# A flat edge-attention loop: bodies of four edge slots with eight gather buffers, in place of eight slots with four buffers

## What was changed

A body has four edge slots in place of eight, and there are eight gather buffers in place of four, so the buffered slots stay 32. An iteration of the flat loop has eight bodies in place of four. `MAIN`, the most bodies of a tile, becomes 16 in place of 8, and `ALL_BODIES`, the width of the tables that VectorE computes ahead of the loop (`past` is `ALL_BODIES` x 25), becomes 424 in place of 212. Every use of `R` and `SETS` in the functions above follows. TensorE sums 5 terms per body in place of 9, and carry, state store and the small operations come once per four slots.

```diff
--- before.py
+++ after.py
@@ -691,8 +691,8 @@
-R = 8
-SETS = 4
+R = 4
+SETS = 8
 SLOTS = 64
 MAIN = SLOTS // R
```

## The program it belongs to

```python
def _L0_gnn_ref(nfeat, attn_bias, Wq, Wk, Wv, Wo, src, dst):
    HEADS = 8; HEAD_DIM = 32; SCALING = HEAD_DIM ** (-0.5)
    n = nfeat.shape[0]
    q = (nfeat @ Wq.T).reshape(n, HEADS, HEAD_DIM) / SCALING
    k = (nfeat @ Wk.T).reshape(n, HEADS, HEAD_DIM)
    v = (nfeat @ Wv.T).reshape(n, HEADS, HEAD_DIM)
    attn = jnp.einsum('ehd,ehd->eh', k[src], q[dst])
    attn = attn + attn_bias
    m = jax.ops.segment_max(attn, dst, num_segments=n)
    a = jnp.exp(attn - m[dst])
    s = jax.ops.segment_sum(a, dst, num_segments=n)
    a = a / s[dst]
    out = jax.ops.segment_sum(v[src] * a[:, :, None], dst, num_segments=n)
    return out.reshape(n, FEAT) @ Wo.T
...
x = x + _L0_gnn_ref(_layernorm(x, axis=-1), edge_attr_8, L0_gnn_Wq, L0_gnn_Wk, L0_gnn_Wv, L0_gnn_Wo, src, dst)
```

## Baseline

| what | value |
|---|---|
| median of three runs | 6141.64 us |
| the profiled execution's own time | 6142.86 us |
| its span | 6141.3 us |
| granted TensorE clock, mean over the span | 0.822 |
| TensorE matmul busy | 3907.1 us (64%) |
| VectorE busy | 2617.9 us (43%) |
| ScalarE busy | 1354.4 us (22%) |
| GpSimd busy | 1086.1 us (18%) |
| software DMA queue (the gathers) | 83440 packets, 265.92 MB |
| bodies in the attention loop | 116 (each with 8 gathers: 928) |

### One profiled run, no edit

One profiled execution on the slowest core, in us unless ns is written; L12 is line 12 of the kernel. 1 busy time (PEld: TensorE's weight loads), 2 busy tenths in 40 slices (PEclk: granted clock), 3 DMA queues, 4 the chain that ended last, 5 costly groups with the idle time before them and its releaser, 6 DMA issues. The chain is left out here.

```text
span 6141.3 us, 58554 instructions
## 1 busy us (share of the span) xinstructions
PE 3907.1 (64%) x18927; PEld 3150.9 (51%) x18927; DVE 2617.9 (43%) x3350; ACT 1354.4 (22%) x2799; POOL 1086.1 (18%) x1159
## 2 busy tenths in 40 slices
PE   1042444444444459973777619998399559689999
PEld 1021333333333347752776607776288448567777
DVE  8724555555566431115777532112466420321111
ACT  0000111111111123220444403333055200022222
POOL 0025555555555300020000030000000000000000
PEclk9985777777777769985888858999599779789999
DMA  0034555555555320011333341000344344300000
GB/s 3 11 118 133 153 170 169 172 175 173 170 171 174 112 90 13 16 29 38 129 129 165 135 121 41 13 9 22 84 140 135 103 163 169 100 27 9 9 9 9
DMA packets 296943, 584.35 MB, mean 95 GB/s; under 512 B 76086, under 2 KB 206796, under 8 KB 286764
## 3 DMA queue, kind: packets, MB, share of 16 engines
q0 software_dynamic: 83440, 265.92, 14.9%
q1 hardware_dynamic: 199036, 235.65, 11.3%
q10 hardware_dynamic: 14400, 81.93, 4.0%
HBM read 435.91 MB, written 147.47 MB: 95 GB/s over the span
## 5 line engine op out<-in xcount | busy, mean ns | idle before, releaser
L1115 PE MATMUL gnn_p_msg<-gnn_msg,gnn_ident 128*128 128x264 f32 x2088 | 662.1, 486 | 941.4 <-issue 779.2
L1115 PEld LDWEIGHTS gnn_p_msg<-gnn_msg,gnn_ident 128*128 128x128 f32 x2088 | 502.0, 246 | 1101.5 <-issue 806.2
L1059 POOL DMA_INDIRECT gnn_got<-kv,gnn_index x928 | 877.6, 946 | 632.8 <-DVE gnn_msg L1174 361.5
L663 DVE SCALAR_TENSOR_TENSOR ffn_acc<-ffn_pC,ffn_gates,ffn_acc 128x256 f32<-128x256 f32 x550 | 244.9, 480 | 1249.7 <-PE ffn_pC L547 1249.7
L547 PE MATMUL ffn_pC<-ffn_wc,ffn_h 128*128 128x256 f32 x3000 | 697.1, 392 | 13.0 <-DVE ffn_acc L652 13.0
L517 PE MATMUL ffn_pA<-ffn_all_xT,ffn_wa 128*128 x2400 | 671.9, 436 | 5.6 <-ACT ffn_h L467 5.6
L547 PEld LDWEIGHTS ffn_pC<-ffn_wc,ffn_h 128*128 128x128 f32 x3000 | 590.3, 197 | 106.1 <-DVE ffn_acc L652 20.8
L517 PEld LDWEIGHTS ffn_pA<-ffn_all_xT,ffn_wa 128*128 128x128 f32 x2400 | 460.0, 192 | 199.0 <-issue 10.7
L467 ACT ACTIVATE ffn_h<-ffn_pA,ffn_hb 128x256 f32<-128x256 f32 (+1 forms) x560 | 294.9, 528 | 835.6 <-PE ffn_pA L517 835.6
L1542 PE MATMUL tables_p_pair<-tables_spread,tables_hot 128*128 128x100 f32 x3328 | 408.7, 290 | 5.4 <-DVE tables_hot L1516 5.4
L1542 PEld LDWEIGHTS tables_p_pair<-tables_spread,tables_hot 128*128 128x128 f32 x3328 | 406.5, 206 | 10.6 <-DVE tables_hot L1516 10.6
(11 more groups left out here) (302 smaller groups left out, 3738.6 us busy)
## 6 DMA issues: line engine op xcount, KB each, us to landing
weight_table<-tables_weight_slab SPq DMA_DIRECT2D x13, 3200.0 KB, 9.2
count_table<-tables_count_row SPq DMA_DIRECT2D x13, 3200.0 KB, 10.2
gnn_slab<-weight_table ACTq DMA_DIRECT2D x25, 1600.0 KB
gnn_cell<-count_table ACTq DMA_DIRECT2D x50, 576.0 KB, 3.7
ffn_x<-x SPq DMA_DIRECT2D x30, 640.0 KB
state<-gnn_out SPq DMA_DIRECT2D x116, 136.0 KB
gnn_got<-kv,gnn_index POOLq DMA_INDIRECT x928
gnn_cell<-count_table ACTq DMA_DIRECT2D x25, 448.0 KB, 3.3
```

What stands on the lines that cost most here:

```text
L1059: pool.indirect_dma_start(out=got[k][:, r, :], out_offset=None, in_=kv_dram, in_offset=rows_at(index[k][:, r:r + 1])).then_inc(gathered[k] ...
L1115: last = nc.tensor.matmul(p_msg[v][:, 0:MSG], ident[:], msg[v][:, r].rearrange("p h d -> p (h d)"), start=(r == 0), stop=(r == R))
```

## Timing with the edit

The edit saved 2.0% of the run time.

The changed kernel takes 6026.59 us (median of eight runs, 6019.11 to 6035.35), beside 6147.74 us (eight runs, 6135.81 to 6167.76) for the kernel before on the same chip. The ratio is 0.9803, with a 95% interval of 0.9788 to 0.9819: about 121 us, or 2.0%, faster. The profiled execution has a span of 6030.3 us, against 6141.3 us before.

The account below looks back on a forecast made before the run. The prediction took GpSimd's gather bursts and VectorE's stalls, blocking each other by turns, to bound the attention loop. Loop 1520 to 1310 us, plan plus 12: 6141 - 210 + 12 = about 5945 us, range 5790 to 6200.

Parts of the forecast that it names:

- VectorE and GpSimd block each other by turns: Attention loop before the change: VectorE stands still 12.67 us before line 1180, then GpSimd waits 8.88 us for a buffer.
- the "remote" wait: VectorE's 12.67 us stall before line 1180, whose cause the trace calls only "remote"; taken to be tied to the gather burst.
- the second half of the turn: GpSimd's wait for VectorE to release a gather buffer, 8.88 us before; forecast to shrink from 9 to about 5.5 us.
- The time of a body: Attention loop: 13.2 us per eight-slot body before; 5.8 to 6.4 us per half body forecast, loop 1310 us against 1520.
- a burst of 16 us and one wait for a release in four bodies: Loop, VectorE still stalling after some 16 us: four bodies cost 20 + 5.5 = 25.5 us, 6.4 each, 1400 us in all.
- bursts of seven buffers: Loop, GpSimd's gather bursts growing to seven buffers: 35 + 5.3 = 40.3 us, 5.8 us a body, 1270 us in all.
- 5.3 us for VectorE's own work: VectorE's need per half body in the loop: large operations halve to about 1.15 us each, small ones stay.
- The rival: Loop: VectorE stalls 12.67 us per 24 gathers; half body 7.4 us, 220 take 1630, total near 6260; chance of slower 0.18.
- Bodies and plan: Loop: 216 to 224 bodies, some 875 gathers. Plan ahead of it: four large VectorE operations double, 5.7 us more each, costing 12.

## Looking back

### Why the prediction was right in direction and its gain too large

The prediction was 5945 us with a range of 5790 to 6200, and faster with a chance of 0.78. The kernel took 6026.59 us against 6147.74, a gain of 121 us where 197 were forecast.

**The main cause of the gain.** It has two parts. First, tiles are padded to a multiple of four slots and not of eight. With the old padding put back into the changed kernel, 928 gathers in place of 896, its ratio to the kernel before rose from 0.9803 to 0.9909: 65 us of the 121, give or take some 14. Second, at equal padding, bodies of four slots with eight buffers gained the other 56 us. There VectorE waits less for TensorE's sum: in the changed kernel its idle time before the carried term (line 1180) is 181 us and not 519, a gain of which 106 us more busy time and 111 us more of other gaps took back almost two thirds. The signal for a sum comes less late, a median of 5.0 us in place of 16.2.

**That VectorE and GpSimd block each other by turns: right for the kernel before.** Seven of eight gathers left out, with all of VectorE's and TensorE's work kept, removed every wait before line 1180 and brought a body from 13.16 to 8.60 us. The prediction took the "remote" wait to belong to a burst of gathers, and it does: 29 of the 34 late signals come within 2.3 us of the start of the 24th gather of an unbroken run. In the changed kernel the second half of the turn is gone, as GpSimd waits for no release.

**What the stall is: left open in the prediction, now better known.** It is TensorE's late semaphore increment, a median of 16.2 us late in 34 sums of the kernel before, and of 5.0 us in 58 sums after. It depends on three things.

- It needs GpSimd's indirect DMAs, whatever they carry: with rows of 36 bytes in place of 2048 for seven of eight, 33 GB/s in place of 171, the time stayed at 6158.5 us beside 6155.4.
- It shrinks with shorter runs of gathers: with two buffers in place of four and still nine products to a sum, the runs are mostly of 8 or 16 gathers and not of 24, and the delay is 8.8 us.
- It shrinks with fewer products in the sum: with two in place of nine, under runs of mostly 32 gathers, the 27 increments that the trace has come within 0.7 us, and VectorE waits 2.6 us in all before line 1180.

The change shortens both, the sum from nine products to five and the runs from 24 gathers to at most 12 after the first. How much of the step from 16.2 to 5.0 us each of the two makes was not separated. As ScalarE's instructions were delayed too (262 us of idle time, 245 of it with no releaser, before one line in the run with two products), the delay is not TensorE's alone.

**The time of a body: the term that was mis-sized.** The prediction took 210 us off the loop, 1520 to 1310 us. The loop gained 121.7 us and took 1391.9, 224 bodies at 6.24 us. The 1310 us lay between two cases: a burst of 16 us and one wait for a release in four bodies (6.4 us a body, 1400 us), and bursts of seven buffers (5.8 us, 1270 us). The first comes close to the measured time, but by luck. In both cases GpSimd's gathers plus one wait for a released buffer set the pace. In the changed kernel GpSimd never waits for a release, and stands still 238.5 us for an index instead, while VectorE never waits for a gathered row; so VectorE's own chain sets the pace. Per body it is busy 4.55 us, the small gaps are 1.06 us (237.1 / 224), and the wait before line 1180 is 0.81 us (180.5 / 224): 6.4 us with some overlap. The prediction's 5.3 us for VectorE's own work was 0.3 too low, and the unbroken runs of 16 and of 28 gathers that its two cases need did not come: the longest after the first has 12.

**The rival, a stall that goes with the number of gathers (12.67 us for 24 of them, 6260 us): refuted.** The idle time before line 1180 is 180.5 us for 896 gathers, 0.20 us each, where it was 519.1 / 928 = 0.56.

**Bodies and plan: nearly right.** 216 to 224 bodies were forecast and 224 run, at the upper end because the loop rounds up to eight. The operations that VectorE makes ahead of the loop doubled as forecast (5.7 to 11.2 us each). The start of the first product moved by 20.3 us (560.3 to 580.6) where 12 were given, and of this 13.4 us go with the eight buffers rather than with these operations: with four slots and only four buffers the first product starts at 567.2 us. ScalarE writes eight index blocks and not four before it stages the first query, and from the first gather on the writes come 3.5 to 5 us apart and not 0.65.

**What the prediction did not ask: whether eight buffers help.** They cost time. Four slots with four buffers took 5985.57 us, ratio 0.9735 (0.9714 to 0.9755), 42 us less than the changed kernel, with 6.22 us a body; the four bodies of rounding and the later start make the difference. And eight slots with two buffers gained 1.7% on the kernel before: a shallower run-ahead of GpSimd lowered the wait for the sum from 519 to 229 us.

**What stays open.** How issuing an indirect DMA holds up another engine's signal was not isolated. The Trainium skill ("DMA: Bandwidth & Descriptors", section "SWDGE vs HWDGE vs iDMA") says that for such DMAs GpSimd computes each descriptor and appends it to rings in SBUF, from which the DMA engines take it. No run here shows the rings; the run with small rows fits any cause that counts the DMAs or their descriptors and none that counts bytes, and the number of DMAs was never separated from the number of their rows. All timed runs also have a recorded span and clock, so no run here tells whether the recording takes part in the delay.

### What to carry to other kernels

Where GpSimd issues indirect DMAs back to back, look at the semaphore times of the other engines and not only at their ends: an idle span ended by "remote" or by nothing, while the named producer is long done, can be the producer's own late signal. Make the work behind such a signal short, and give the consumer other work to cover it. Deeper buffering of the gathers does not help once they are not what is waited for; here it lengthened the start of the loop and its rounding, and with eight slots two buffers were faster than four. Count rounded-up units on their own (padding, loop rounding), since here they were worth as much as the shorter waits.

### What the runs showed of the hardware

- TensorE's semaphore increment can come 12.6 to 29.0 us after the start of the product that carries it (33 sums of the kernel before), in a stretch in which GpSimd issues indirect DMAs every 1.25 us. Otherwise it comes after 0.4 us (median of the 76 other sums seen).
- Sequencer instructions of SyncE and ScalarE (register operations and the like; median 51 ns) are held up too and then take about 700 ns each. From 602 to 608 us of the kernel before, in a long run of gathers, the trace has six of them. From 560 to 1500 us there are 168 that took 600 to 800 ns in the kernel before, 191 with small rows, 371 in the changed kernel, 609 with a sum of two products, and none with one gather in eight.
- An indirect DMA's issue costs GpSimd 0.946 us for 128 rows of 2048 bytes and 0.944 for 128 rows of 36 bytes.
